# Weighing the values in quarters of four heads instead of halves of eight, and where those quarters stand in TensorE's order

## The chip, the cores and the metric

The kernel runs on the 8 cores of one Trainium2 chip. Each core computes 4 of the 32 batch entries and exchanges nothing with the others. A core has TensorE (PE, whose weight loads are shown as PEld), VectorE (DVE), ScalarE (ACT), GpSimd (POOL) and a DMA queue on SyncE (SP). The metric is the device time of the slowest core in microseconds (us).

## The reference, cut to what matters

```python
def masked_attn(q, k, v, valid_keys):
    scores = jnp.einsum('bhqd,bhkd->bhqk', q, k) / math.sqrt(HD)
    scores = jnp.where(valid_keys[:, None, None, :], scores, jnp.finfo(scores.dtype).min)
    return jnp.einsum('bhqk,bhkd->bhqd', jax.nn.softmax(scores, axis=-1), v)
x = rmsnorm(tokens, attn_norm_w)                              # B, S, D = 4, 128, 128 on a core
scale, shift = jnp.split(modulation @ film_w.T + film_b, 2, axis=-1)
x = x * (1.0 + 0.1 * jnp.tanh(scale))[:, None, :] + shift[:, None, :]
q, k, v = jnp.split(x @ qkv_w.T + qkv_b, 3, axis=-1)          # 16 heads of 8 numbers each
q, k = (apply_rope(q), apply_rope(k))
tokens = tokens + merge_heads(masked_attn(q, k, v, valid)) @ out_w.T + out_b
query, src = rmsnorm(tokens, sq_norm_w), rmsnorm(seq_tokens, s_norm_w)
cq, ck, cv = query @ wq.T + bq, src @ wk.T + bk, src @ wv.T + bv            # split into heads
update = (merge_heads(masked_attn(cq, ck, cv, valid)) @ mha_out_w.T + mha_out_b) * valid_rows
gate = jax.nn.sigmoid(jnp.concatenate([tokens, update], axis=-1) @ gate_w.T + gate_b)
tokens = tokens + gate * update
g, val = jnp.split(rmsnorm(tokens) @ gu_w.T + gu_b, 2, axis=-1)
return tokens + jax.nn.silu(g) * val @ down_w.T + down_b
```

## The kernel before

A core has 4 batch entries, and each has two attentions: one over its own tokens (SELF) and, once that is added, one over the side sequence (CROSS). That makes 8 **units** n = 0 to 7: 0 to 3 are SELF of the entries 0 to 3, 4 to 7 are CROSS. A unit has 16 heads in four **quarters** j = 0 to 3 of four heads each. Every engine has one instruction stream that is written out by hand, and semaphores tie the streams together; no scheduler changes the order.

For a quarter, TensorE makes the scores twice. The first time (into the banks `ps_a`, lines L301 and L319) they lie with the queries on the partitions, so that DVE can take each row's maximum (`maxima`, L862). POOL splits the maxima into bf16 parts (`split_tops`), TensorE turns them (`turn_tops`, L334) and ACT keeps them (`keep_top`, L703). The second time (into `ps_b`, lines L311 and L325) the scores lie with the keys on the partitions, the maximum is already subtracted by a product with the turned maxima (L311), and ACT takes the exponential of a whole quarter in one instruction of 128x512 (`exps`, L697), from `ps_b` into `probs`. Then `weigh` (L349) multiplies `probs` with the values, one head to a column tile of 32 columns of the array, four column tiles side by side. Values lie in `v_pad` with 26 columns to a head and a column of ones, which makes the sum of the exponentials. Two heads, j = 0 and j = 1, add up into the same 32 rows of `ps_o`, one in rows 0 to 7 and one in rows 8 to 15. `divide` on DVE (L870 to L880) takes `ps_o`, divides, and writes `att`.

TensorE's program is a row of 17 **bursts**, `burst(k)`, k = 0 to 16. Up to burst 15, a burst makes first scores of two quarters and second scores of two others in turns, on four row tiles of 32 rows; the last does second scores alone. An even burst k = 4, 6, 8 and so on does the second scores of quarters 0 and 1 of unit (k-2)/2, the odd one behind it those of quarters 2 and 3. Between bursts stand other products:

- behind an even burst (in the text: a **short gap**) the product with the output weights (`out_product`, L361) of the unit before, and what else there is: in gap 4 (behind burst 4) the cross keys (`dense("ck")`, L267), in gap 6 the cross values (`values("cv")`, L262), in gap 8 one bias product (L366), in gap 10 nothing;
- behind an odd burst (a **long gap**) `turn_tops` of the unit after, `weigh` of the unit in two halves r = 0 and r = 1 with `turn_root` (L376) between them, and the cross queries (`dense("cq")`, L267 `norm,wm`). The half r = 0 waits for the exponentials of quarters 0 and 1, the half r = 1 for those of 2 and 3, since `weigh` waits for `exp_done` up to 2(r+1) quarters.

In the middle of the odd bursts 5 to 11, after two of its four heads, stands `mean_square` (L370), which waits for a square that ACT makes (L712) of a sum that DVE makes (L887) of `out_product`. From burst 12 on the order is a list written out by hand, in which the products behind the cross attention (`out_mo`, `gate_product`, `squares_3`, `root_3`, `hidden_units`, `down`) stand between the last bursts and the last halves of `weigh`.

## Time and profile before

| what | value |
|---|---|
| median of the runs before | 88.04 us (2 runs, 87.98 to 88.11) |
| the profiled execution | 88.2 us |
| its span on the slowest core, from the first to the last instruction | 86.4 us (the 8 cores: 85.5 to 86.4) |
| busy: PE, PEld, DVE, ACT, POOL | 77.5, 59.4, 52.5, 45.3, 28.7 us |

The profile shows one execution. Times in its rows count from the span's start; some 1.8 us of the execution's time lie outside the span. A matmul row gives its start, how long it is in flight, and its number of passes: one fp32 matmul of the program is two passes, so that a half of eight matmuls reads x16.

### The profile page before, as it was taken

What the parts mean: (1) busy time and instruction counts of PE and PEld (TensorE: products, weight loads), DVE (VectorE), ACT (ScalarE), POOL (GpSimd) and SP (SyncE); (2) the same over time, 40 slices, a digit from 0 to 9 for tenths busy, and PEclk for the clock granted to TensorE, in tenths of its full rate; (3) what the DMA queues carried; (4) which work ended last, traced back from release to release, by engine and by line L of the source; (5) the groups of instructions that cost most, each with busy time, mean ns of one, the idle gap of its engine ahead of it and who ended that gap; (6) DMA issues with size and microseconds to landing.
All of it is one profiled execution on the core that took longest, in us unless ns stands there. A gap on an engine that the chain in (4) does not pass through costs nothing.

```text
span 86.4 us, 2711 instructions; the slowest of 8 cores (85.5 to 86.4 us)
## 1 busy us (share of the span) xinstructions
PE 77.5 (90%) x1111; PEld 59.4 (69%) x1111; DVE 52.5 (61%) x132; ACT 45.3 (52%) x116; POOL 28.7 (33%) x63
## 2 busy tenths in 40 slices
PE   3927999799989999999999999798899999999970
PEld 1306695588958658868667567666786779889950
DVE  4510659899567478577777676677701677648340
ACT  2801728657798773772572572873628825521200
POOL 7940052666900225525524624604201300340000
PEclk9999999999999999999999999999999999999998
DMA  1654796600000000000000000000000000100111
GB/s 35 123 114 163 147 280 224 213 0 8 4 8 0 4 8 0 0 8 0 0 0 8 0 4 8 0 0 8 0 0 0 8 0 0 30 0 8 30 30 30
DMA packets 2484, 3.24 MB, mean 37 GB/s; under 512 B 412, under 2 KB 1820, under 8 KB 2472
## 3 DMA queue, kind: packets, MB, share of 16 engines
q1 hardware_dynamic: 2184, 2.99, 12.9%
q10 hardware_dynamic: 288, 0.08, 0.9%
q8 instruction: 9, 0.15, 0.7%
q14 instruction: 3, 0.02, 0.1%
HBM read 2.80 MB, written 0.26 MB: 35 GB/s over the span
## 4 chain that ended last, share of the span: by engine, by line
PE 70%; ACT 12%; DMA 7%; issue 5%; DVE 4%; SPq 0%; DVEq 0%
PE ps_a L319 10%; ACT probs L697 8%; DMA we<-w_early 7%; PE ps_g L256 7%; PE ps_o L349 7%; PE ps_b L325 5%; PE ps_g L399 4%; PE ps_g L319 4%; PE ps_g L267 4%; PE ps_g L413 3%; PE ps_a L301 3%; PE ps_b L232 2%; PE ps_b L399 2%; PE ps_g L262 2%; PE ps_b L311 2%
## 5 line engine op out<-in xcount | busy, mean ns | idle before, releaser
L697 ACT ACTIVATE probs<-ps_b 128x512 f32<-128x512 f32 x30 | 16.7, 595 | 12.2 <-PE ps_b L325 12.2
L325 PE MATMUL ps_b<-by_head,keys 32*128 32x128 f32 x240 | 17.7, 274 | 0.0
L862 DVE TENSOR_REDUCE top<-ps_a 128x4 f32<-128x512 f32 x21 | 13.9, 684 | 5.9 <-PE ps_a L319 3.2
L319 PE MATMUL ps_a<-keys,by_head 32*128 32x128 f32 x168 | 17.0, 275 | 0.0
L325 PEld LDWEIGHTS ps_b<-by_head,keys 32*128 32x128 f32 x240 | 16.2, 186 | 0.0
L319 PEld LDWEIGHTS ps_a<-keys,by_head 32*128 32x128 f32 x168 | 15.7, 186 | 0.2
L349 PE MATMUL ps_o<-probs,v_pad 128*32 128x128 f32 x256 | 10.3, 279 | 0.7 <-ACT probs L697 0.2
L541 POOL TENSOR_TENSOR rt<-ms,minus_half 128x1 f32<-128x1 f32 x8 | 4.4, 552 | 18.4 <-ACT ms L708 18.4
L319 PE MATMUL ps_g<-keys,by_head 32*128 32x128 f32 x72 | 10.1, 274 | 0.0
L319 PEld LDWEIGHTS ps_g<-keys,by_head 32*128 32x128 f32 x72 | 9.3, 186 | 0.1
L349 PEld LDWEIGHTS ps_o<-probs,v_pad 128*32 128x32 f32 x256 | 6.0, 109 | 2.9 <-ACT probs L697 1.8
L591 POOL TENSOR_TENSOR by_head<-cross_q,col 128x512 f32<-128x512 f32 x4 | 4.5, 1126 | 10.0 <-ACT cross_q L690 10.0
L862 DVE TENSOR_REDUCE top<-ps_g 128x4 f32<-128x512 f32 x9 | 6.2, 685 | 2.4 <-PE ps_a L319 2.4
L311 PE MATMUL ps_b<-top_t,ones_mask 32*128 32x512 bf16 x30 | 7.2, 385 | 0.4
L232 PE MATMUL ps_b<-warm 128*128 128x512 bf16 x13 | 6.1, 631 | 1.3 <-POOL warm L609 1.3
L256 PE MATMUL ps_g<-xm,we 128*128 128x128 f32 x32 | 6.0, 357 | 0.6 <-ACT xm L671 0.6
L256 PEld LDWEIGHTS ps_g<-xm,we 128*128 128x128 f32 x32 | 5.4, 260 | 1.6 <-issue 1.5
L870 DVE STREAM_TRANSPOSE turned<-ps_o 128x256 f32<-128x256 f32 x8 | 3.6, 450 | 4.4 <-PE ps_o L349 4.4
L301 PE MATMUL ps_a<-ones_mask,pick 32*128 32x512 bf16 x21 | 6.1, 384 | 0.0
L703 ACT ACTIVATE top_t<-ps_g 128x512 bf16<-128x512 bf16 x8 | 4.8, 602 | 1.1 <-PE ps_g L334 1.1
L605 POOL CAST top_part<-top 128x16 bf16<-128x16 f32 x8 | 2.0, 254 | 9.2 <-DVE top L862 8.9
L545 POOL TENSOR_TENSOR rt<-ms,minus_half 128x2 f32<-128x2 f32 (+1 forms) x3 | 2.4, 813 | 7.2 <-ACT ms L741 6.3
(174 smaller groups left out, 162.1 us busy)
## 6 DMA issues: line engine op xcount, KB each, us to landing
wl<-w_late SPq DMA_DIRECT2D x1, 960.0 KB, 6.6
x_in<-x_tok SPq DMA_DIRECT2D x2, 128.0 KB, 2.3
we<-w_early SPq DMA_DIRECT2D x1, 256.0 KB, 5.2
s_in<-side_tok SPq DMA_DIRECT2D x1, 256.0 KB, 3.3
wm<-w_mid SPq DMA_DIRECT2D x1, 256.0 KB, 3.5
x_t<-x_feat SPq DMA_DIRECT2D x1, 256.0 KB, 4.6
out<-result SPq DMA_DIRECT2D x4, 64.0 KB, 1.6
we<-w_early SPq DMA_DIRECT2D x1, 128.0 KB, 5.8
```

The costliest lines, as they stand in the source:

```text
L232: pe.matmul(ps_b[k % 2][:, :], warm[:, 0:128], warm[:, :], start=True, stop=True)
L256: mm = pe.matmul(to[:, of(i)], we[:, w, :], xm[:, of(b)], start=True, stop=True)
L301: pe.matmul(bank_of_a(n, j)[:, :].rearrange("q (h k) -> q h k", h=HT), pick[rows, :], ones_mask[rows, of(b)].unsqueeze(1).to_broadcast([QU ...
L311: pe.matmul(bank_of_b(n, j)[:, :], ones_mask[rows, of(b)], top_t[rows, n % 2, :], start=True, stop=False)
L319: mm = pe.matmul(bank_of_a(n, j)[:, of(h)], by_head[ph][rows, b, h, :], keys[ph][rows, of(b)], start=False, stop=h == HT - 1)
L325: mm = pe.matmul(bank_of_b(n, j)[:, of(h)], keys[ph][rows, of(b)], by_head[ph][rows, b, h, :], start=False, stop=h == HT - 1)
L349: mm = pe.matmul(ps_o[32 * c:32 * c + 32, u * 256:(u + 1) * 256].rearrange("p (b r q) -> p r b q", r=2, q=32)[:, r], v_pad[ph][:, b, at:at ...
L399: mm = pe.matmul(to[:, of(j)], wl[:, at + j, :], norm3[:, of(b)], start=False, stop=j == CH - 1)
L591: pool.tensor_tensor(by_head[CROSS][:, b, :, :], cross_q[:, of(b)].unsqueeze(1).to_broadcast([D, HT, S]), col[:, C_HEAD:C_HEAD + HT].unsqu ...
L697: act.activation(probs[:, n % 2, j * HT * S:(j + 1) * HT * S], bank_of_b(n, j)[:, :], ACT.Exp, scale=SCALE).then_inc(exp_done, 1)
L703: act.activation(top_t[:, n % 2, :], src[:, :].bitcast(BF16)[:, 0:HT * S], ACT.Copy).then_inc(taken_sem(("top", n)), 1)
L862: dve.tensor_reduce(top[:, n, HT * j:HT * (j + 1)], bank_of_a(n, j)[:, :].rearrange("p (h k) -> p h k", h=HT), AX.X, ALU.max, negate=True) ...
```

## The change

`weigh` now takes a range of quarters. A quarter i takes the four heads 4i to 4i+3, each in a column tile of its own, and waits only for its own exponential, `exp_done` up to i+1. Quarters 0 and 1 add up into the same rows of `ps_o`, and so do 2 and 3. Each pair of heads that shares 32 rows is thereby another one, and the order of the weights' rows (`kept`, on the host) and the columns of ones in `v_pad` (two POOL memsets of as many elements as before) follow that. In the order of TensorE, quarter 0 of units 1 to 4 moves from the long gap into the short gap before it, right behind `out_product` and ahead of `ck`, `cv` and the bias product; quarter 1 stays where the first half stood, and quarters 2 and 3 stand where the second half stood. Unit 0 keeps its place. In the list behind burst 12 the quarters of units 5 to 7 are spread likewise.

```diff
-            def weigh(n, r):
+            def weigh(n, first, last=None):
                 ph, b = divmod(n, NB)
                 u = n % 2
-                if r == 0:
-                    taken(pe, "v" if ph == SELF else "cv")
-                    wait(pe, o_taken, n)
-                pe.wait_ge(exp_done, NQ * n + 2 * (r + 1))
-                for j in range(2):
-                    for c in range(4):
-                        h = 8 * r + 2 * c + j
+                for i in range(first, (first if last is None else last) + 1):
+                    if i == 0:
+                        taken(pe, "v" if ph == SELF else "cv")
+                        wait(pe, o_taken, n)
+                    pe.wait_ge(exp_done, NQ * n + i + 1)
+                    r, j = divmod(i, 2)
+                    for c in range(HT):
+                        h = HT * i + c
                         at = 26 * h - 8 * j
                         mm = pe.matmul(
...
-                if r == 1:
-                    mm.then_inc(pv_done, 1)
+                    if i == NQ - 1:
+                        mm.then_inc(pv_done, 1)
...
                     if n >= -1:
-                        weigh(n + 1, 0)
+                        weigh(n + 1, 0 if n < 0 else 1, 1)
                     if 0 <= n < NB:
                         turn_root(("r2", n), 2, n)
                     if n >= -1:
-                        weigh(n + 1, 1)
+                        weigh(n + 1, 2, 3)
...
                 if 0 <= n < NB:
                     out_product(n)
+                    weigh(n + 1, 0)
...
             out_mo(0, G0)
+            weigh(5, 0)
             gate_product(0, G1)
             burst(13)
             turn_tops(6, G0)
-            weigh(5, 0)
+            weigh(5, 1)
             squares_3(0, G1)
-            weigh(5, 1)
+            weigh(5, 2, 3)
             burst(14)
             out_mo(1, G0)
             root_3(0, G1)
+            weigh(6, 0)
...
             hidden_units(0, 0, G1)
+            weigh(6, 1)
             burst(15)
             turn_tops(7, G0)
-            weigh(6, 0)
             squares_3(1, G2)
+            weigh(6, 2)
             burst(16)
-            weigh(6, 1)
+            weigh(6, 3)
             hidden_units(0, 1, G0)
+            weigh(7, 0)
             root_3(1, G2)
-            weigh(7, 0)
+            weigh(7, 1, 2)
             out_mo(2, B0)
-            weigh(7, 1)
+            weigh(7, 3)
...
-    kept = np.arange(D).reshape(2, 4, 2, HD).transpose(1, 0, 2, 3).reshape(-1)
+    kept = np.arange(D).reshape(2, 2, 4, HD).transpose(2, 0, 1, 3).reshape(-1)
```

In the new file L349 is L351, L361 is L363, L366 is L368, L370 is L372, L376 is L378, L384 and L386 are L386 and L388, L395 and L399 are L397 and L401. Three places in TensorE's order follow, each before and after. Names in brackets are the semaphores that a row waits for; a row of `ps_o` is `weigh`.

Short gap 4, before: `out_product`, the cross keys, and the start of burst 5.

```order
L361 MATMUL ps_g<-att,wm 128x128 [waits att_set,bank1_emptied]
L267 MATMUL ps_g<-side_t,wm 128x512 [waits bank0_emptied]
L301 MATMUL ps_a<-ones_mask,pick 128x512 [waits self_heads_masked,heads_by_act,max_done,k_summed,mask_set]
L301 MATMUL ps_a<-ones_mask,pick 128x512 [waits max_done]
L311 MATMUL ps_b<-top_t,ones_mask 128x512 [waits exp_done] x2
```

After:

```order
L363 MATMUL ps_g<-att,wm 128x128 [waits att_set,bank1_emptied]
L351 MATMUL ps_o<-probs,v_pad 32x4x32 [waits exp_done,o_taken,bank1_emptied]
L351 MATMUL ps_o<-probs,v_pad 32x4x32 x3
L267 MATMUL ps_g<-side_t,wm 128x512 [waits bank0_emptied]
L301 MATMUL ps_a<-ones_mask,pick 128x512 [waits self_heads_masked,heads_by_act,max_done,k_summed,mask_set]
L301 MATMUL ps_a<-ones_mask,pick 128x512 [waits max_done]
L311 MATMUL ps_b<-top_t,ones_mask 128x512 [waits exp_done] x2
```

The four matmuls of unit 1's quarter 0, with their wait for the exponential, now stand between `out_product` and the cross keys.

Long gap 5, before: `turn_tops`, the two halves of unit 1 with `turn_root` between them, and the cross queries.

```order
L334 MATMUL ps_g<-eye_b,top_part 128x128 [waits top_split,bank0_emptied]
L334 MATMUL ps_g<-eye_b,top_part 128x128 x3
L349 MATMUL ps_o<-probs,v_pad 32x4x32 [waits exp_done,o_taken,bank1_emptied]
L349 MATMUL ps_o<-probs,v_pad 32x4x32 x7
L376 MATMUL ps_g<-eye,rt 128x128 [waits root2_set,bank1_emptied]
L349 MATMUL ps_o<-probs,v_pad 32x4x32 [waits exp_done]
L349 MATMUL ps_o<-probs,v_pad 32x4x32 x7
L267 MATMUL ps_g<-norm,wm 128x128 [waits bank0_emptied,bank1_emptied]
L301 MATMUL ps_g<-ones_mask,pick 128x512 [waits max_done,bank0_emptied]
```

After:

```order
L334 MATMUL ps_g<-eye_b,top_part 128x128 [waits top_split,bank0_emptied]
L334 MATMUL ps_g<-eye_b,top_part 128x128 x3
L351 MATMUL ps_o<-probs,v_pad 32x4x32 [waits exp_done]
L351 MATMUL ps_o<-probs,v_pad 32x4x32 x3
L378 MATMUL ps_g<-eye,rt 128x128 [waits root2_set,bank1_emptied]
L351 MATMUL ps_o<-probs,v_pad 32x4x32 [waits exp_done]
L351 MATMUL ps_o<-probs,v_pad 32x4x32 x3
L351 MATMUL ps_o<-probs,v_pad 32x4x32 [waits exp_done]
L351 MATMUL ps_o<-probs,v_pad 32x4x32 x3
L267 MATMUL ps_g<-norm,wm 128x128 [waits bank0_emptied,bank1_emptied]
```

Twelve matmuls are left of the sixteen, and the last eight are two groups with a wait each.

The list behind burst 14, before: `out_mo(1)`, `root_3(0)`, `gate_product(1)`, `hidden_units(0, 0)`, burst 15, `turn_tops(7)` and the first half of unit 6.

```order
L267 MATMUL ps_g<-att,wl 128x128 [waits bank0_emptied,att_set]
L376 MATMUL ps_g<-eye,rt 128x128 [waits root3_set,bank1_emptied]
L384 MATMUL ps_g<-t,wl 128x128 [waits bank2_emptied,max_done]
L386 MATMUL ps_g<-upd,wl 128x128 [waits bank0_emptied]
L395 MATMUL ps_g<-gu_part 128x512 [waits gu_step,bank1_emptied]
L399 MATMUL ps_g<-norm,wl 128x128 [waits bank1_emptied]
L399 MATMUL ps_g<-norm,wl 128x128 x3
L311 MATMUL ps_b<-top_t,ones_mask 128x512 [waits exp_done] x2
L325 MATMUL ps_b<-by_head,keys 128x128 x8
L334 MATMUL ps_g<-eye_b,top_part 128x128 [waits top_split,bank0_emptied]
L334 MATMUL ps_g<-eye_b,top_part 128x128 x3
L349 MATMUL ps_o<-probs,v_pad 32x4x32 [waits exp_done,o_taken,bank0_emptied]
```

After:

```order
L267 MATMUL ps_g<-att,wl 128x128 [waits bank0_emptied,att_set]
L378 MATMUL ps_g<-eye,rt 128x128 [waits root3_set,bank1_emptied]
L351 MATMUL ps_o<-probs,v_pad 32x4x32 [waits exp_done,o_taken,bank0_emptied]
L351 MATMUL ps_o<-probs,v_pad 32x4x32 x3
L386 MATMUL ps_g<-t,wl 128x128 [waits bank2_emptied,max_done]
L388 MATMUL ps_g<-upd,wl 128x128 [waits bank0_emptied]
L397 MATMUL ps_g<-gu_part 128x512 [waits gu_step,bank1_emptied]
L401 MATMUL ps_g<-norm,wl 128x128 [waits bank1_emptied]
L401 MATMUL ps_g<-norm,wl 128x128 x3
L351 MATMUL ps_o<-probs,v_pad 32x4x32 [waits exp_done]
L351 MATMUL ps_o<-probs,v_pad 32x4x32 x3
L311 MATMUL ps_b<-top_t,ones_mask 128x512 [waits exp_done] x2
```

Two quarters of unit 6 have moved ahead of burst 15, one ahead of `gate_product(1)` and one behind `hidden_units(0, 0)`; nothing of unit 6 is left between `turn_tops(7)` and `squares_3(1)`.

## Rows read from the trace of the kernel before

**Rows 1.** The page, busy us (share) xinstructions by engine:

```profile
PE 77.5 (90%) x1111; PEld 59.4 (69%) x1111; DVE 52.5 (61%) x132; ACT 45.3 (52%) x116; POOL 28.7 (33%) x63
```

**Rows 2.** Chain that ended last: start us, us, what; long gap 5, then behind burst 15:

```profile
31.16 0.60 ACT probs L697
31.81 0.64 PE ps_o L349 x16
...
65.02 0.49 ACT top_t L703
```

**Rows 3.** Timeline of PE, long gap 5: start us, us in flight, what, xpasses:

```profile
31.40 0.32 PE L376 MATMUL ps_g<-eye,rt 128*128 128x128 f32 x1
31.81 0.64 PE L349 MATMUL ps_o<-probs,v_pad 128*32 128x128 f32 x16
32.39 0.48 PE L267 MATMUL ps_g<-norm,wm 128*128 128x128 f32 x2
```

**Rows 4.** The same view, first 0.23 us of that second half:

```profile
31.81 0.42 PE L349 MATMUL ps_o<-probs,v_pad 128*32 128x128 f32 x8
```

**Rows 5.** Timeline of DVE, long gap 5:

```profile
31.79 0.34 DVE L892 SCALAR_TENSOR_TENSOR norm<-t,col,ps_g 128x128 f32<-128x128 f32 x1
```

**Rows 6.** Timeline of PE, long gap 3 (unit 0):

```profile
25.07 0.65 PE L349 MATMUL ps_o<-probs,v_pad 128*32 128x128 f32 x16 [0.24 <-ACT probs L697]
```

**Rows 7.** Timeline of PE, short gap 4 and burst 5:

```profile
27.45 0.49 PE L361 MATMUL ps_g<-att,wm 128*128 128x128 f32 x2
27.77 1.02 PE L267 MATMUL ps_g<-side_t,wm 128*128 128x512 f32 x2
28.73 0.39 PE L301 MATMUL ps_a<-ones_mask,pick 32*128 32x512 bf16 x2
...
28.95 0.27 PE L319 MATMUL ps_a<-keys,by_head 32*128 32x128 f32 x2
...
29.53 0.38 PE L370 MATMUL ps_g<-mean_col,sq 128*128 128x1 f32 x2
```

**Rows 8.** The page, exponentials: count | busy us, mean ns of one | idle before:

```profile
L697 ACT ACTIVATE probs<-ps_b 128x512 f32<-128x512 f32 x30 | 16.7, 595 | 12.2 <-PE ps_b L325 12.2
```

**Rows 9.** Timeline of ACT, short gaps 4, 6 and 8:

```profile
27.63 1.09 ACT L697 ACTIVATE probs<-ps_b 128x512 f32<-128x512 f32 x2 [0.39 <-PE ps_b L325]
...
34.20 1.09 ACT L697 ACTIVATE probs<-ps_b 128x512 f32<-128x512 f32 x2 [0.92 <-PE ps_b L325]
...
40.80 1.09 ACT L697 ACTIVATE probs<-ps_b 128x512 f32<-128x512 f32 x2 [0.92 <-PE ps_b L325]
42.30 0.31 ACT L712 ACTIVATE sq<-t 128x128 f32<-128x128 f32 x1 [0.41 <-DVE t L887]
```

**Rows 10.** Timeline of PE, short gap 6:

```profile
34.37 1.06 PE L262 MATMUL ps_g<-wm,side_t 128*128 128x128 f32 x8
35.36 0.39 PE L301 MATMUL ps_a<-ones_mask,pick 32*128 32x512 bf16 x1
```

**Rows 11.** Timeline of PE, short gap 8 and burst 9:

```profile
40.97 0.28 PE L366 MATMUL ps_g<-col,wl 128*128 128x1 f32 x2
41.18 0.39 PE L301 MATMUL ps_g<-ones_mask,pick 32*128 32x512 bf16 x1
...
41.47 0.86 PE L311 MATMUL ps_b<-top_t,ones_mask 32*128 32x512 bf16 x2
...
42.70 0.38 PE L370 MATMUL ps_g<-mean_col,sq 128*128 128x1 f32 x2
```

**Rows 12.** Timeline of PE, the list behind burst 14:

```profile
62.91 0.39 PE L311 MATMUL ps_b<-top_t,ones_mask 32*128 32x512 bf16 x2
...
65.56 0.87 PE L311 MATMUL ps_b<-top_t,ones_mask 32*128 32x512 bf16 x2
...
67.84 0.39 PE L395 MATMUL ps_g<-gu_part 128*128 128x512 bf16 x1
...
70.72 0.49 PE L384 MATMUL ps_b<-t,wl 128*128 128x128 f32 x2
```

More of the change, by code:

```diff
@@ L624, in _ @@
             for ph in range(2):
-                heads = v_pad[ph][:, :, :].rearrange("t b (n c) -> t (b n) c", c=52)
-                pool.memset(heads[:, :, 16:17], 1.0).then_inc(pads_set, 1)
-                pool.memset(heads[:, :, 35:36], 1.0).then_inc(pads_set, 1)
+                heads = v_pad[ph][:, :, :].rearrange("t b (r j c w) -> t (b r) j c w", j=2, c=HT, w=26)
+                pool.memset(heads[:, :, 0, :, 16:17], 1.0).then_inc(pads_set, 1)
+                pool.memset(heads[:, :, 1, :, 9:10], 1.0).then_inc(pads_set, 1)
             pool.wait_ge(pads_set, 5)
```

## The prediction

> **What bounds the kernel now.** I read the busy times first. TensorE is busy for 77.5 us, far ahead of DVE and ACT [rows 1], so a wait of TensorE is rare, and what counts is where it waits and for whom. The chain of waits says where: in the long gap it goes from burst 5 through the exponential of the last quarter to the second half of `weigh`, and only then on to TensorE's next product [rows 2]. Long gaps 7, 9 and 11 repeat these rows within 0.02 us. So the long gap ends on ACT and on what TensorE has to do behind ACT's last exponential; work that TensorE does ahead of that exponential is free there. The next question is what a quarter costs and what else waits in each gap; that is read from the timelines of PE, ACT and DVE, gap by gap.
>
> **Price of a quarter.** A half of `weigh` holds TensorE from 31.81 to the start of the next product at 32.39, 0.58 us [rows 3]. Its first 8 passes are in flight for 0.42, all 16 for 0.64 [rows 3, 4]; the second 8 passes therefore add 0.22, and a pass of four column tiles stands 0.11 behind the one before. A quarter alone then holds TensorE for 0.58 - 0.22 = 0.36 us, and two quarters in one go for 0.58. Cutting a half in two, with other work between, costs 0.14. The number of matmuls and their shapes are unchanged, and the two memsets of POOL write as many elements as before; these edits cost nothing.
>
> **The long gaps.** The exponential of quarter 3 ends at 31.16 + 0.60 = 31.76, and TensorE takes up 0.05 later [rows 2]. Before, a whole half follows (0.58); afterwards quarter 3 alone (0.36), since quarter 2 needs only its own exponential, which ends some 0.5 earlier (two in 1.09 us, [rows 9]), and quarter 1 alone leaves `turn_root` 0.22 earlier than its 31.40 [rows 3]. TensorE would be free at 31.81 + 0.36 = 32.17 instead of 32.39. What is late next is DVE: the cross queries need `norm2`, which ends at 31.79 + 0.34 = 32.13 [rows 5], so they could start at 32.18 with the same 0.05. I take 0.20 for each of the four gaps 5, 7, 9 and 11. If `turn_root` does not move (its root comes from POOL), it ends near 31.61, quarters 2 and 3 run from about 31.72 for 0.58, and the gap gives only 0.09; more than 0.22 it cannot give, as quarter 3 stays behind its exponential. In gap 3 there is no cross query, and the second half waited 0.24 for ACT with nothing to do [rows 6]; quarter 2 now runs in that wait: 0.22. Together -1.02 us (bounds -1.10 and -0.36).
>
> **Short gaps 4 and 6.** Here quarter 0 stands behind a wait. In gap 4 the first of the two exponentials starts at 27.63 [rows 9], takes 0.595 [rows 8] and reaches TensorE at 28.27. Before, `out_product` at 27.45 was followed by the cross keys at 27.77, which need no exponential and held TensorE until burst 5 at 28.73 [rows 7]: 0.96 us that covered ACT's work. Queued behind quarter 0 are now the cross keys, and behind these the whole of burst 5. TensorE stands idle from 27.77 to 28.27, weighs until 28.63, does the cross keys until 29.59: burst 5 starts 0.86 later. A part comes back: `mean_square` stands in the burst at 29.53, although four passes of 0.11 after the heads' start at 28.95 it could have stood at 29.39 [rows 7]; it waited 0.14 for ACT's square, which does not move, and no longer does. Net +0.72. Gap 6 is the same with the cross values: exponential from 34.20 [rows 9], at TensorE at 34.85, quarter until 35.21 instead of a start at 34.37 [rows 10], +0.84, less about 0.12 by the same wait: +0.72. Together +1.44. The bounds for each are 0, as in the next gaps, and 0.86.
>
> **Short gaps 8 and 10.** Nothing long stands here. In gap 8 the exponential reaches TensorE at 40.80 + 0.595 + 0.05 = 41.45 [rows 8, 9]; the quarter ends at 41.81, the bias product (0.21 before the first mask, [rows 11]) at 42.02. Masks of 0.22 (28.73 to 28.95, [rows 7]) and four passes of 0.11 bring `mean_square` to 42.68. Before, TensorE also waited in this gap: the second mask of second scores was in flight until 41.47 + 0.86, so it had started near 41.94, and `mean_square` stood at 42.70, held by ACT's square, 42.30 + 0.31 [rows 9, 11]. So the quarter fits beside waits that are there anyway. Gap 10, without the bias product, has more room. I take 0, with 0.14 each as the upper bound.
>
> **The list behind burst 12.** In gap 12 a quarter is put behind `out_mo(0)`, beside a wait for ACT, at 0 to 0.36; in gap 13, a long gap, 0.22 comes back as in gap 3. I take 0 for the pair, since that stretch waits on both sides (bounds -0.22 and +0.14). Behind burst 14, quarter 0 of unit 6 stands beside the wait of `gate_product(1)` for ACT, near 0; quarter 1 stands behind `hidden_units(0, 0)`, straight before burst 15, with nothing to hide it: burst 15 at 62.91 [rows 12] moves by 0.36 to 0.38. The half that is taken out behind burst 15 does not pay for that: burst 16 starts at 65.56 [rows 12], 0.05 after `keep_top` of ACT ends at 65.02 + 0.49 [rows 2], and that instruction hangs on ACT's steps behind burst 15, not on `weigh`. So burst 16 keeps the 0.38. Behind it, one quarter of unit 6 is left instead of a half (-0.22), and unit 7 stands in three groups instead of two (+0.14) before `gate_product(2)` at 70.72 [rows 12]. +0.30 (bounds 0 and +0.6).
>
> **Sum.** -1.02 + 1.44 + 0 + 0 + 0.30 = +0.72 us on the profiled execution's 88.2. Its span of 86.4 and the 1.8 around it change by nothing else. That execution lies 0.16 above the median of the runs, 88.04, and I put the sum on the median: 88.8 us.
>
> The order shows 8 more groups of `weigh` than before, and each group starts and ends next to products on another cut of the array. The rows above show 0.14 for each such cut [rows 3, 4]. The Trainium skill, page "TensorEngine Tiling (Array Packing)", section "Tiling Modes", says that changing the tiling mode drains the TensorE; by that rule alone the 8 groups would cost 8 x 0.14 = 1.1 us on TensorE, wherever they stand. By the rows some of these drains stand beside waits, and the sum counts only the others.
>
> **Rivals.** (a) The other side, faster: gaps 4 and 6 behave like gap 8, and quarter 0 fits beside waits of burst 5 and 7. Then -1.02 + 0.30 = -0.72, 87.3 us. For it: in gaps 8 and 10 exactly that holds. Against it: before burst 5 only 0.14 of waiting shows. It decides from the point where each of the two gaps costs less than 0.36 instead of 0.72. (b) The change does nothing that can be seen: the idle time ahead of quarter 0 is filled after all, and gaps 4 and 6 cost a bare quarter each. Then -1.02 + 0.72 + 0.30 = 0, 88.0 us. Against it: in the trace the products start in the order in which they are written, and the exponential does not end earlier. (c) The long gaps give nothing: the cross queries start 0.26 after `norm2` ends [rows 3, 5], and if that distance belongs to DVE's answer and not to `weigh`, they start at 32.39 whatever stands ahead. Then only gap 3 gives its 0.22: -0.22 + 1.44 + 0.30 = +1.52, 89.6 us. Against it: 0.05 is what ACT's answer takes. (d) No drain is hidden: the quarters of gaps 8, 10, 12 and 14 pay 0.14 each. +0.72 + 0.56 = +1.28, 89.3 us. This is where the page's rule would lead.
>
> **How the numbers follow.** I give the forecast 0.58, with 88.4 to 89.3 as its own range (the long gaps at -0.8, or gap 6 dearer, at the one end, the bounds of the list at the other); (a) 0.12, (b) 0.12, (c) 0.10, (d) 0.06, others 0.02. From 87.3, case (a), to 89.4 the range leaves out (c) and little else. Two per cent, about what a measurement of this kernel can tell from no change, is 1.76 us: below 86.28 nothing here leads, 0.02; above 89.80 lie the upper ends of (c) and (d), 0.06; the rest, 0.92, lies within.
>
> **What would show it.** In the profile after: the cross keys of gap 4 start about 0.85 later behind `out_product`, with TensorE idle for 0.5 ahead of quarter 0; burst 5 has no wait ahead of `mean_square`; the cross queries of gap 5 start about 0.4 behind the end of the last exponential instead of 0.63; gaps 8 and 10 keep their length from burst to `mean_square`; burst 15 stands behind a lone quarter, and burst 16 still 0.05 behind `keep_top`. The prediction is wrong if gap 4 keeps its length, or if the long gaps get shorter by more than 0.22.

## The result and the profile after

| kernel | median | runs |
|---|---|---|
| before, in the same jobs | 88.15 us (87.81 to 88.73) | 10 |
| after | 91.19 us (90.63 to 92.56) | 11 |

The ratio is 1.0315, with a 95% interval of 1.0276 to 1.0354: the change makes the kernel 3%, or 2.8 us, slower. (All ratios here are taken from the executions in which neither die was slowed, the medians from all.) The forecast was 88.8 us; its own range ended at 89.3, the next at 89.4, and two per cent above it at 89.80. The result lies above all of them.

The first view is that of the cores, then the page's busy times, which answer to [rows 1]:

```profile
core 1: 90.1 us, clock 0.981
...
core 3: 87.8 us, clock 1.000
```

```profile
PE 79.8 (89%) x1111; PEld 59.9 (67%) x1111; DVE 52.8 (59%) x132; ACT 45.7 (51%) x116; POOL 28.4 (31%) x63
```

The profiled execution of after took 92.0 us; its cores 0 and 1 had a granted clock of only 0.62 and 0.57 from 68 to 72 us. So I read core 3, which kept the full clock, against core 3 of before (span 85.8); the other five cores that kept it there agree with core 3 within 0.04 us in every row of the table below. Counts of instructions are those of before. The chain does not tell where the time went, but the distance from burst to burst does. Measured from the first mask product of burst k (L301, from burst 15 on L311) to that of the next, on a core at full clock of each kernel, in us:

| from burst to burst | before | after | in place (e1) | bank (e2) | late (e3) | list filled (e9) | best (e12) |
|---|---|---|---|---|---|---|---|
| 3 to 4 (long) | 3.70 | 3.48 | 3.48 | 3.49 | 3.48 | 3.48 | 3.48 |
| 4 to 5 (short) | 2.50 | 3.55 | 2.50 | 3.55 | 2.85 | 3.55 | 2.50 |
| 5 to 6 (long) | 4.07 | 4.02 | 4.05 | 3.91 | 4.02 | 4.02 | 3.94 |
| 6 to 7 (short) | 2.56 | 3.59 | 2.53 | 3.59 | 2.89 | 3.59 | 2.54 |
| 7 to 8 (long) | 4.04 | 4.02 | 4.02 | 3.91 | 4.02 | 4.02 | 3.91 |
| 8 to 10 | 6.57 | 6.83 | 6.55 | 6.72 | 6.55 | 6.83 | 6.44 |
| 10 to 12 | 6.57 | 6.55 | 6.55 | 6.44 | 6.55 | 6.55 | 6.44 |
| 12 to 13 | 2.82 | 3.14 | 2.82 | 3.14 | 3.14 | 3.14 | 2.82 |
| 13 to 14 (long) | 3.31 | 3.22 | 3.22 | 3.22 | 3.22 | 3.22 | 3.22 |
| 14 to 15 | 4.24 | 4.63 | 4.28 | 4.63 | 4.63 | 4.28 | 4.28 |
| 15 to 16 | 2.65 | 2.83 | 2.65 | 2.83 | 2.83 | 2.83 | 2.65 |
| 16 to the end | 20.83 | 20.72 | 20.83 | 20.71 | 20.69 | 20.72 | 20.61 |

From burst 0 to the end, after is 2.7 us longer. (The spans of the two cores differ by only 2.0, since core 3 of after reached burst 0 earlier, at 12.85 instead of 13.56, ahead of everything that the change touches.) Gaps 4 and 6 give +1.0 each, 8 gives +0.3, 12 gives +0.3, the list behind burst 14 gives +0.5, and the long gaps give back only gap 3's 0.22, gap 13's 0.09 and 0.02 to 0.05 in each of the others.

Short gap 4 of after, timeline of PE, answers to [rows 7]:

```profile
25.94 0.49 PE L363 MATMUL ps_g<-att,wm 128*128 128x128 f32 x2
26.86 0.43 PE L351 MATMUL ps_o<-probs,v_pad 128*32 128x128 f32 x8 [0.43 <-ACT probs L704]
27.22 1.13 PE L267 MATMUL ps_g<-side_t,wm 128*128 128x512 f32 x2
28.28 0.39 PE L301 MATMUL ps_a<-ones_mask,pick 32*128 32x512 bf16 x2
...
28.50 0.27 PE L319 MATMUL ps_a<-keys,by_head 32*128 32x128 f32 x2
...
29.04 0.38 PE L372 MATMUL ps_g<-mean_col,sq 128*128 128x1 f32 x2
```

The quarter is a row of 8 passes with a wait ahead of it, and the cross keys start 1.28 behind `out_product`, where it was 0.32. Timeline of ACT in the same kernel, short gap 4 and long gap 5, answers to [rows 9] and [rows 2]:

```profile
26.12 1.08 ACT L704 ACTIVATE probs<-ps_b 128x512 f32<-128x512 f32 x2 [0.18 <-PE ps_b L325]
...
30.18 1.08 ACT L704 ACTIVATE probs<-ps_b 128x512 f32<-128x512 f32 x2 [0.46 <-PE ps_b L325]
31.16 0.61 ACT L710 ACTIVATE top_t<-ps_g 128x512 bf16<-128x512 bf16 x1
```

The first of the two exponentials of 0.595 [rows 8] ends at 26.715; the quarter starts 0.145 later. Long gap 5, timelines of PE and of DVE, answer to [rows 3] and [rows 5]:

```profile
30.70 0.32 PE L378 MATMUL ps_g<-eye,rt 128*128 128x128 f32 x1
30.95 0.80 PE L351 MATMUL ps_o<-probs,v_pad 128*32 128x128 f32 x16
31.91 0.46 PE L267 MATMUL ps_g<-norm,wm 128*128 128x128 f32 x2 [0.15 <-ACT top_t L710]
```

```profile
31.30 0.34 DVE L899 SCALAR_TENSOR_TENSOR norm<-t,col,ps_g 128x128 f32<-128x128 f32 x1
```

The last exponential ends at 30.18 + 1.08 = 31.26, so the last quarter starts near 31.31 and leaves TensorE free at 31.67, as forecast. `norm2` ends at 31.64. The cross queries still start only at 31.91: what they wait for is `keep_top` of ACT, which ends at 31.16 + 0.61 = 31.77. The same instruction in before, timeline of ACT:

```profile
31.64 0.61 ACT L703 ACTIVATE top_t<-ps_g 128x512 bf16<-128x512 bf16 x1
```

It ended at 32.25, and the cross queries started 0.14 later, at 32.39 [rows 3]. The first half of the same gap (timeline of PE) shows when TensorE itself would have been free:

```profile
30.83 0.65 PE L349 MATMUL ps_o<-probs,v_pad 128*32 128x128 f32 x16
```

It held TensorE for 0.57, to 31.40 [rows 3], so the second half, from 31.81, let go at 32.38. Before the change `keep_top` and the second half ended together, within 0.01 us; whatever is cut off the half only uncovers `keep_top`. The cross queries of after start 0.65 behind the end of the last exponential (31.91 and 31.26), where it was 0.63 and 0.4 was forecast.

### The profile page after: what moved, and what is told of

Read it like the earlier page. It is cut to its first block, busy times and chain, and to the rows that moved or that the text cites. A ratio compares the mean times of both kernels' runs of the same rounds, so it can differ in the third digit from the quotient of the medians.

```text
span 90.1 us, 2711 instructions; the slowest of 8 cores (87.8 to 90.1 us)
## 1 busy us (share of the span) xinstructions
PE 79.8 (89%) x1111; PEld 59.9 (67%) x1111; DVE 52.8 (59%) x132; ACT 45.7 (51%) x116; POOL 28.4 (31%) x63
## 4 chain that ended last, share of the span: by engine, by line
PE 70%; ACT 10%; DMA 6%; issue 5%; DVE 4%; SPq 1%; DVEq 0%
PE ps_a L319 10%; PE ps_o L351 8%; DMA eye<-tables 6%; PE ps_g L256 6%; ACT probs L704 6%; PE ps_b L325 5%; PE ps_g L401 4%; PE ps_g L319 4%; PE ps_g L267 4%; PE ps_a L301 4%; PE ps_g L415 3%; PE ps_g L262 2%; PE ps_b L232 2%; PE ps_b L401 2%; PE ps_g L372 2%
## 5 line engine op out<-in xcount | busy, mean ns | idle before, releaser
L325 PE MATMUL ps_b<-by_head,keys 32*128 32x128 f32 x240 | 18.2, 283 | 0.0
L325 PEld LDWEIGHTS ps_b<-by_head,keys 32*128 32x128 f32 x240 | 17.0, 195 | 0.0
L351 PE MATMUL ps_o<-probs,v_pad 128*32 128x128 f32 x256 | 12.8, 287 | 2.2 <-ACT probs L704 2.2
L351 PEld LDWEIGHTS ps_o<-probs,v_pad 128*32 128x32 f32 x256 | 5.4, 109 | 6.2 <-issue 3.4
L311 PE MATMUL ps_b<-top_t,ones_mask 32*128 32x512 bf16 x30 | 6.5, 394 | 0.0
L301 PE MATMUL ps_a<-ones_mask,pick 32*128 32x512 bf16 x21 | 5.8, 385 | 0.0
L401 PEld LDWEIGHTS ps_g<-norm,wl 128*128 128x128 f32 x32 | 4.4, 197 | 0.2
```

Source lines behind the costliest of these rows:

```text
L301: pe.matmul(bank_of_a(n, j)[:, :].rearrange("q (h k) -> q h k", h=HT), pick[rows, :], ones_mask[rows, of(b)].unsqueeze(1).to_broadcast([QU ...
L311: pe.matmul(bank_of_b(n, j)[:, :], ones_mask[rows, of(b)], top_t[rows, n % 2, :], start=True, stop=False)
L325: mm = pe.matmul(bank_of_b(n, j)[:, of(h)], keys[ph][rows, of(b)], by_head[ph][rows, b, h, :], start=False, stop=h == HT - 1)
L351: mm = pe.matmul(ps_o[32 * c:32 * c + 32, u * 256:(u + 1) * 256].rearrange("p (b r q) -> p r b q", r=2, q=32)[:, r], v_pad[ph][:, b, at:at ...
L401: mm = pe.matmul(to[:, of(j)], wl[:, at + j, :], norm3[:, of(b)], start=False, stop=j == CH - 1)
```

## The experiments

All kernels compute the whole reference. Each median is compared with the kernel before on the same chip.

**e1, quarters in place.** The quarters and their own waits stay, the order of before comes back.

```diff
-                        weigh(n + 1, 0 if n < 0 else 1, 1)
+                        weigh(n + 1, 0, 1)
...
-                    weigh(n + 1, 0)
...
-            weigh(6, 1)
             burst(15)
             turn_tops(7, G0)
+            weigh(6, 0, 1)
             squares_3(1, G2)
-            weigh(6, 2)
             burst(16)
-            weigh(6, 3)
+            weigh(6, 2, 3)
...
```

Units 5 and 7 and quarter 0 of unit 6 go back in the same way.

> The new weigh, with a wait for each quarter, in the old places: quarters 0 and 1 where the first half stood, 2 and 3 where the second stood, in the loop and in the list. Nothing moves into a short gap. Forecast's view (the long gap ends with quarter 3, DVE just behind): gap 3 gives 0.22, each of the gaps 5, 7, 9, 11 gives 0.1 to 0.2, gap 13 0.2, so 87.0 to 87.4 us. Theory K (the cross queries wait for keep_top on ACT, which must empty the bank they are put in) and theory N (they wait for norm2 on DVE): gap 3 gives 0.22, gaps 5 to 11 give 0.0 to 0.05, so 87.6 to 87.9 us.

Measured: 88.05 against 88.30, ratio 0.9957 (0.9923 to 0.9991). Long gaps 5 and 7 get 0.02 shorter, and so does each of the steps from 8 to 10 and from 10 to 12; gap 3 gives 0.22 and gap 13 0.09. So own exponentials alone give next to nothing where there are cross queries, and the loss is all in where the quarters stand.

**e2, another bank.** After, with the cross queries in the bank of `turn_root` instead of that of `turn_tops`.

```diff
-                        dense(("cq", n), wm[:, W_CQ, :], norm2[:, of(n)])
+                        dense(("cq", n), wm[:, W_CQ, :], norm2[:, of(n)], 1, held_at[("r2", n)][0])
```

> The changed kernel, with one thing else: the cross queries go into the bank of turn_root, which norm2 empties, instead of the bank of turn_tops, which keep_top empties. Theory K: the long gaps 5, 7, 9 and 11 get 0.15 to 0.25 us shorter each, against the changed kernel -0.6 to -1.0 us. Theory N (norm2 on DVE sets their start): no change within 0.1 us.

Measured: 91.56 against 88.30, ratio 1.0365 (1.0287 to 1.0442). The median shows no gain over after, so what the trace gains is not shown in the runs; in its profile cores 6 and 7 lost clock. On core 1, at full clock, each long gap is 0.11 shorter than in after, less than expected. Timelines of PE, ACT and DVE there:

```profile
31.36 0.80 PE L351 MATMUL ps_o<-probs,v_pad 128*32 128x128 f32 x16
32.20 0.46 PE L267 MATMUL ps_g<-norm,wm 128*128 128x128 f32 x2
```

```profile
31.57 0.60 ACT L710 ACTIVATE top_t<-ps_g 128x512 bf16<-128x512 bf16 x1
```

```profile
31.71 0.34 DVE L899 SCALAR_TENSOR_TENSOR norm<-t,col,ps_g 128x128 f32<-128x128 f32 x1
```

The cross queries now start 0.03 behind `keep_top` (32.17), too soon to be its answer (0.05 at the least), and 0.15 behind `norm2` (32.05). The bank was the bound, and DVE is the next one, 0.11 further on.

**e3, quarter 0 late.** After, with quarter 0 behind the cross keys, the cross values and the bias product.

```diff
                     out_product(n)
-                    weigh(n + 1, 0)
...
+                if 0 <= n < NB:
+                    weigh(n + 1, 0)
```

> The changed kernel, with quarter 0 in the short gaps behind the cross keys, the cross values and the bias product instead of ahead of them. Theory W (the loss of gaps 4 and 6 is TensorE's idle time ahead of quarter 0): the idle time of about 0.5 to 0.6 us goes, the quarter's own 0.36 and 0.1 in the product behind it stay; gaps 4 and 6 get 0.5 to 0.6 us shorter each, against the changed kernel -1.0 to -1.2 us. Rival P (a lone quarter is dear wherever it stands, by the changes of the array's cut): less than 0.2 us each.

Measured: 90.58 against 88.30, ratio 1.0162 (1.0051 to 1.0273), from four runs between 89.2 and 90.8, too few for the size. In the trace gaps 4 and 6 fall by 0.70 each, more than the 0.5 to 0.6 expected, and gap 8 by 0.3. Timeline of PE, core 2:

```profile
26.96 0.49 PE L363 MATMUL ps_g<-att,wm 128*128 128x128 f32 x2
27.28 1.02 PE L267 MATMUL ps_g<-side_t,wm 128*128 128x512 f32 x2
28.23 0.43 PE L351 MATMUL ps_o<-probs,v_pad 128*32 128x128 f32 x8
28.59 0.39 PE L301 MATMUL ps_a<-ones_mask,pick 32*128 32x512 bf16 x2
```

With the exponential covered, the quarter costs its bare 0.36 from 28.23 to 28.59, and the cross keys hold TensorE for 0.95 again instead of 1.06. Of the 1.05 that gap 4 lost in after, 0.70 thus came from the place: 0.60 of idle time ahead of the quarter (`out_product` starts at 25.94 and takes 0.32, the quarter starts at 26.86), and 0.10 in the cross keys. Where those 0.10 arise shows in the weight loads of the cross keys, in after and then in e3:

```profile
27.22 0.30 PEld L267 LDWEIGHTS ps_g<-side_t,wm 128*128 128x128 f32 x2 [0.20 <-issue]
```

```profile
27.17 0.30 PEld L267 LDWEIGHTS ps_g<-side_t,wm 128*128 128x128 f32 x2
```

In e3 the load starts 0.11 ahead of the first pass (27.28), beside `out_product`; in after, behind the quarter, it starts with the pass (27.22).

**e4 and e8, one part each.** e4 has after's loop with e1's list (the first edit, a part of it); e8 has e1's loop with after's list (the second).

```diff
-            weigh(6, 1)
             burst(15)
             turn_tops(7, G0)
+            weigh(6, 0, 1)
             squares_3(1, G2)
-            weigh(6, 2)
             burst(16)
-            weigh(6, 3)
+            weigh(6, 2, 3)
```

```diff
-                        weigh(n + 1, 0 if n < 0 else 1, 1)
+                        weigh(n + 1, 0, 1)
...
-                    weigh(n + 1, 0)
```

> The loop of the changed kernel (quarter 0 in the short gaps up to 10), and the list behind burst 12 in the old order, in halves as pairs of quarters. By the lengths from burst to burst of the two profiles the list carries +0.32 -0.09 +0.39 +0.18 -0.11 = +0.7 us of the loss and the loop +2.0: against the kernel before +1.9 to +2.2 us. Rival: the list is also where the clock falls in some executions and so carries half of the loss or more; then +1.4 us or less.

> The other half of e4_loop_only: the loop with the quarters in their old places, the list behind burst 12 as in the changed kernel. By the lengths from burst to burst +0.7 us from burst 12 on and -0.25 in the loop. Theory H: in every profile with this list one or two cores fell to the half clock between 64 and 72 us, in none with the old list; so some cores show the same here, and the time is +1.2 to +1.8 us against the kernel before. Rival: the clock falls because of the whole kernel's longer idle times; then no core falls here, and the time is +0.4 to +0.6 us.

Measured: e4 89.99 against 88.30, ratio 1.0195 (1.0134 to 1.0255); e8 89.44 against 88.16, ratio 1.0109 (1.0054 to 1.0165). The lengths of each part are those it has in after, so the two add up. The traces give the list about 0.7 us (+0.32, +0.35, +0.18, -0.11 on e1); the runs give it more (by the ratios of e8 and e1, 1.3 us), and in e8's profile cores 0, 2 and 6 lost clock between 64 and 72 us, in e4's none did.

**e9, the list filled.** After, with quarter 1 of unit 6 behind `turn_tops(7)`, where TensorE waits.

```diff
             hidden_units(0, 0, G1)
-            weigh(6, 1)
             burst(15)
             turn_tops(7, G0)
+            weigh(6, 1)
             squares_3(1, G2)
             weigh(6, 2)
```

> The changed kernel with quarter 1 of unit 6 put back behind turn_tops(7), where TensorE stood idle, instead of ahead of burst 15. From burst 14 to 15 0.36 to 0.39 us shorter, from 15 to 16 as before the change (2.65) or up to 0.1 more; -0.4 to -0.5 us by the profile. Theory H: the idle time behind burst 15 is what lets the clock fall, so no core falls between 64 and 72 us, and the measured gain is larger than the profile's, -0.8 to -1.2 us. Rival: cores still fall, and the gain is that of the profile or is lost in it.

Measured: 90.58 (90.52 to 90.73) against 88.16, ratio 1.0281 (1.0249 to 1.0312). Burst 14 to 15 falls from 4.63 to 4.28; 15 to 16 keeps 2.83, where 2.65 to 2.75 was expected, since quarter 2 still stands behind `squares_3(1)`. No core lost clock between 64 and 72 us. By stretches of core 1 of after, then of e9 (length, busy time of PE, PEld, DVE, ACT, POOL, granted clock, DMA):

```profile
66.00:68.00 2.00, 1.45 (x23) 0.94 (x19) 0.00 (x0) 1.58 (x4) 0.00 (x0) 1.00 0.00 0
68.00:70.00 2.00, 2.00 (x34) 1.79 (x36) 0.69 (x1) 0.83 (x3) 0.91 (x2) 0.53 0.03 8
70.00:72.00 2.00, 2.00 (x25) 1.30 (x22) 0.72 (x3) 1.64 (x4) 0.00 (x0) 0.61 0.00 0
```

```profile
66.00:68.00 2.00, 1.80 (x27) 1.00 (x29) 0.00 (x0) 2.00 (x5) 0.00 (x0) 1.00 0.00 0
68.00:70.00 2.00, 2.00 (x48) 1.66 (x42) 1.16 (x3) 1.39 (x5) 0.91 (x2) 1.00 0.03 8
```

After's core has 0.55 us of idle time in the first stretch and is at about half the clock in the next two; e9's has 0.20 and keeps it. But all eight cores of after stand idle for 0.55 to 0.61 us between 64 and 68 us, and six of them keep the clock. So the hole behind burst 15 does not decide alone, and that it plays a part is not shown by one profile each. Where the clock fell, burst 16 to the end took 22.2 us instead of 20.7. The runs do not show the gain of 0.8 to 1.2 us that theory H expected either: after and e9 differ by 0.6 us in their medians and by 0.3 in their ratios, and the trace gives 0.35 without the clock.

**e7, the order of the waits.** After, with the wait for the exponential written ahead of the two others of a quarter 0.

```diff
                 for i in range(first, (first if last is None else last) + 1):
+                    pe.wait_ge(exp_done, NQ * n + i + 1)
                     if i == 0:
                         taken(pe, "v" if ph == SELF else "cv")
                         wait(pe, o_taken, n)
-                    pe.wait_ge(exp_done, NQ * n + i + 1)
```

> The changed kernel with the waits of a quarter written in another order, the exponential first, so that the exponential is the wait that the matmul carries itself and the two others, long fulfilled, stand ahead of it. Theory: quarter 0 starts 0.14 behind its exponential because two waits stand between; it now starts 0.05 behind it, and each of the gaps 4, 6, 8 and 12 gets 0.09 shorter: -0.35 us against the changed kernel by the profile. Rival: 0.14 is what a change of the array's cut costs behind an idle engine; then nothing moves.

Measured: 90.57 against 88.16, ratio 1.0236 (1.0189 to 1.0283). Gaps 4, 6, 8, 10 and 12 are each 0.09 shorter than in after; gap 10's comes back in burst 11. Timelines of ACT and PE, gap 4 on core 6:

```profile
26.45 1.08 ACT L704 ACTIVATE probs<-ps_b 128x512 f32<-128x512 f32 x2 [0.18 <-PE ps_b L325]
```

```profile
26.27 0.49 PE L363 MATMUL ps_g<-att,wm 128*128 128x128 f32 x2
27.10 0.43 PE L351 MATMUL ps_o<-probs,v_pad 128*32 128x128 f32 x8 [0.34 <-ACT probs L704]
27.46 1.13 PE L267 MATMUL ps_g<-side_t,wm 128*128 128x512 f32 x2
```

The exponential ends at 27.045 and the quarter starts 0.055 later. Of the 0.145 of after, 0.09 thus comes from the order of the waits: in after the late wait stands in an instruction of its own ahead of the quarter, in e7 the quarter's first weight load carries it. The cross keys keep their longer 1.13.

**e5, in place with the other bank.** e1 with the edit of e2.

```diff
-                        dense(("cq", n), wm[:, W_CQ, :], norm2[:, of(n)])
+                        dense(("cq", n), wm[:, W_CQ, :], norm2[:, of(n)], 1, held_at[("r2", n)][0])
```

> Quarters in the old places, as in e1_in_place, and the cross queries in the bank of turn_root. By the profile of e2_bank the long gaps lose 0.11 us each when keep_top is out of the way, and norm2 is next, 0.15 ahead of the cross queries. Theory K: gaps 5, 7, 9 and 11 are 0.08 to 0.12 shorter than in e1_in_place; with gap 3 -0.6 to -0.7 us against the kernel before, 87.5 us. Rival: a bank that two products take in turns delays something else (out_product takes its bank next), and the time is that of e1_in_place.

Measured: 87.46 against 88.16, ratio 0.9885 (0.9841 to 0.9928). Up to gap 13 its lengths are those of the table's last column: long gaps 5 and 7 are 0.11 shorter than in e1, the steps from 8 to 10 and from 10 to 12 by 0.11 to 0.12. That is some 0.45 us, and with gaps 3 and 13 a gain of 1.1% over before.

**e6, e10 and e13, `norm2` ahead of the second `maxima`.** If DVE is the bound after the bank, `norm2` can be made earlier. e6 is e2 with this edit, e10 is e5 with it.

```diff
-                for step in a_steps(k):
+                for i, step in enumerate(a_steps(k)):
                     maxima(*step)
+                    if i == 0 and not even and 0 <= n < NB:
+                        keep_norm2(n)
...
-                if not even and 0 <= n < NB:
-                    keep_norm2(n)
```

> The kernel of e2_bank, and on DVE norm2 between the two maxima of the long gap instead of behind both. Theory: in e2_bank norm2 is what the cross queries wait for last; with it earlier the long gap ends with quarter 3, and gaps 5, 7, 9, 11 get 0.05 to 0.11 shorter, to the 0.20 that was forecast (from burst to burst 4.07 before, 3.91 in e2_bank, 3.80 to 3.86 here). Rival: the second maxima and divide come later by what norm2 takes, out_product waits for divide, and the short gap loses what the long one gains.

> The kernel of e5_in_place_bank with norm2 between the two maxima. With quarter 0 in the long gap TensorE's own work there is 0.33 for turn_tops, 0.58 for quarters 0 and 1, 0.25 for turn_root and 0.58 for quarters 2 and 3, 1.74 us against the 1.78 of e2_bank's long gap; so it can give 0.04 us in each of four gaps at most: 0 to -0.15 us against e5_in_place_bank. Rival: divide comes later, and it is 0.1 to 0.4 us slower.

Measured: e6 92.47 against 88.11, ratio 1.0463 (1.0407 to 1.052); e10 90.64 against 88.11, ratio 1.0278 (1.024 to 1.0316). The loss is far beyond the 0.4 us that the rival of e10 allowed. The long gaps did fall (3.91 to 3.83 in e6), but `out_product` came late. Timelines of DVE, POOL and PE, e10, behind long gap 5:

```profile
29.65 1.00 DVE L877 TENSOR_TENSOR quotient<-turned,inverse 128x128 f32<-128x128 f32 x1
```

```profile
29.46 1.04 POOL L593 TENSOR_TENSOR by_head<-cross_q,col 128x512 f32<-128x512 f32 x1 [2.35 <-ACT cross_q L692]
```

```profile
31.14 0.46 PE L363 MATMUL ps_g<-att,wm 128*128 128x128 f32 x2 [0.94 <-DVE att L882]
```

The same quotient in before, on DVE:

```profile
33.29 0.29 DVE L875 TENSOR_TENSOR quotient<-turned,inverse 128x128 f32<-128x128 f32 x1
```

Earlier cross queries make POOL's `by_head` start ahead of DVE's quotient, and the quotient then takes 1.00 instead of 0.29: it ends 0.15 behind `by_head`. The Trainium skill, page "SBUF — State Buffer", section "Who interferes with whom", says that a DVE instruction with two inputs in SBUF contends with a GpSimd instruction that reads SBUF, and that the order of issue decides who blocks; the rows agree. e13 tests it: e10 with POOL's `by_head` waiting for the quotient.

```diff
+                pool.wait_ge(quotient_set, b + 2)
```

> The kernel of e10_in_place_bank_norm, and on POOL the masking of the cross queries (by_head, L591 before) waits until DVE's quotient of the unit in work is done. Theory S: in e10 the quotient took 1.00 us instead of 0.29 because POOL's masking had started 0.19 ahead of it, and all that e10 lost hangs on that; here the quotient takes 0.29 again, short gaps 6, 8, 10 and 12 get back their 0.85 to 1.0 us, and the time is that of e5_in_place_bank, 87.0 to 87.5 us. Rival: the second maxima, which norm2 pushes back, delays divide, and the loss stays: 90 us or more.

Measured: 87.64 against 88.09, ratio 0.9942 (0.9924 to 0.9959). Timelines of DVE and PE, core 1:

```profile
30.94 0.44 DVE L873 STREAM_TRANSPOSE turned<-ps_o 128x256 f32<-128x256 f32 x1
...
31.71 0.29 DVE L878 TENSOR_TENSOR quotient<-turned,inverse 128x128 f32<-128x128 f32 x1
```

```profile
32.49 0.46 PE L363 MATMUL ps_g<-att,wm 128*128 128x128 f32 x2 [0.24 <-DVE att L883]
```

The quotient takes 0.29 again and nearly all of e10's loss is gone, so it was this collision. It is still no better than e5: burst 6 to 7 takes 2.81 instead of 2.54 there, which is more than the 0.02 that each long gap gains. That is the rival of e13, at a smaller size: `divide` (its first step is the transpose above) now comes straight behind the second `maxima`, 0.03 us ahead of the first mask of burst 6 (30.97), where it is 0.31 ahead in e5, and `out_product` waits for it.

**e12, e5 with the list mended.** Quarter 0 of unit 6 goes behind `root_3(0)`, and 1 and 2 ahead of `squares_3(1)`.

```diff
             root_3(0, G1)
+            weigh(6, 0)
...
             turn_tops(7, G0)
-            weigh(6, 0, 1)
+            weigh(6, 1, 2)
             squares_3(1, G2)
             burst(16)
-            weigh(6, 2, 3)
+            weigh(6, 3)
```

> The kernel of e5_in_place_bank, and in the list only the moves of unit 6 that its profile makes cheap: quarter 0 beside the wait of gate_product(1), quarters 1 and 2 behind turn_tops(7) and ahead of squares_3(1), quarter 3 behind burst 16. From burst 14 to 15 +0.0 to +0.05, from 15 to 16 unchanged, behind burst 16 0.22 less: -0.1 to -0.2 us against e5_in_place_bank. Rival: the end is set by divide and the chain behind out_mo, and the 0.22 do not show. Theory H: no core falls between 64 and 72 us, since quarters stand behind turn_tops(7).

Measured: 86.97 (86.91 to 87.16) against 88.11, ratio 0.9877 (0.9847 to 0.9907), the lowest median of all kernels here, though by the ratios it cannot be told from e5 (0.9885). Timeline of PE, core 1, around burst 16, which answers to [rows 12]:

```profile
62.68 0.85 PE L351 MATMUL ps_o<-probs,v_pad 128*32 128x128 f32 x16
63.47 0.38 PE L372 MATMUL ps_g<-mean_col,sq 128*128 128x1 f32 x2
63.80 0.87 PE L311 MATMUL ps_b<-top_t,ones_mask 32*128 32x512 bf16 x2
...
65.49 0.43 PE L351 MATMUL ps_o<-probs,v_pad 128*32 128x128 f32 x8
65.85 0.39 PE L397 MATMUL ps_g<-gu_part 128*128 128x512 bf16 x1
```

Burst 15 to 16 stays at 2.65, and one quarter stands behind burst 16 instead of two: 0.22 less to the end.

## Why the prediction was wrong

The sum was +0.72, and the traces show +2.7. Neither of the prediction's two signs of being wrong came up: it had none for long gaps that keep their length, nor for a short gap that costs more than forecast. By its own steps:

- **Long gaps 5, 7, 9 and 11: -0.20 each, measured -0.02 to -0.05 (e1, in which the bursts are unchanged: -0.02). Wrong.** The quarter behind the last exponential took 0.36, and TensorE was free when forecast. The step that failed is "what is late next is DVE". The cross queries go into the bank that `turn_tops` filled and `keep_top` has to empty; the row in the order, with its wait for `bank0_emptied`, said so ahead of the prediction, and `keep_top` ended 0.14 ahead of the cross queries in before. e1 and e2 show it. Rival (c) had this outcome for the long gaps, with another cause: it took the 0.26 behind `norm2` for DVE's answer. About 0.7 us of the miss. (The weaker bound given for the long gaps, -0.36, is 4 x 0.09 and leaves gap 3 out; with it, it is -0.58.)
- **Gap 3: -0.22. Right** (3.70 to 3.48).
- **Short gaps 4 and 6: +0.72 each, measured +1.0. The mechanism is right, three sizes are wrong.** The cross keys stand behind the wait and the quarter, as said, but the quarter answers 0.145 behind its exponential and not 0.05 (e7: 0.09 of that is the order of its waits); the cross keys behind it hold TensorE for 1.06 instead of 0.96 (e3 has 0.95); and `mean_square` gives back 0.04 in gap 4 and nothing in gap 6, not 0.14 and 0.12, since from the heads' start to `mean_square` it takes 0.54 without any wait, where 0.58 was [rows 7]; in burst 7 it stood 0.77 behind the mask before and after. 0.3 for each gap, 0.6 of the miss. The price of a lone quarter, 0.36, was right to the row.
- **Gap 8: 0, measured +0.26. Wrong; gap 10: 0, right.** The same three sizes, in the rows of after, PE, gap 8:

```profile
42.04 0.43 PE L351 MATMUL ps_o<-probs,v_pad 128*32 128x128 f32 x8 [0.43 <-ACT probs L704]
42.40 0.38 PE L368 MATMUL ps_g<-col,wl 128*128 128x1 f32 x2
42.71 0.39 PE L301 MATMUL ps_g<-ones_mask,pick 32*128 32x512 bf16 x1
...
43.48 0.38 PE L372 MATMUL ps_g<-mean_col,sq 128*128 128x1 f32 x2
```

  The bias product takes 0.31 to the first mask and not 0.21 [rows 11], and `mean_square` stands 0.77 behind the mask and not 0.66. The slack there was real but was 0.02, with nothing left for 0.3.
- **Gaps 12 and 13: 0 for the pair, measured +0.32 and -0.09.** The sum, +0.23, lies outside the bounds of the pair. The quarter in gap 12 stands on the path (e1: 2.82 again), near the upper bound of its price. In gap 13 quarter 2 does not run beside the exponential of quarter 3, as it does in gap 3, because it stands behind `squares_3(0)`, which waits for ACT's square (after, PE):

```profile
58.67 0.38 PE L372 MATMUL ps_g<-mean_col,sq 128*128 128x1 f32 x2 [0.27 <-ACT sq L735]
```

- **List behind burst 14: +0.30, measured +0.46.** Burst 15 moves by 0.39 (0.36 to 0.38 forecast), and what stands behind burst 16 gives back 0.11 (0.08 forecast). The step that failed is "burst 16 keeps 0.05 behind `keep_top`". Rows of after, PE, then ACT:

```profile
66.44 0.38 PE L372 MATMUL ps_g<-mean_col,sq 128*128 128x1 f32 x2 [0.55 <-ACT sq L735]
66.75 0.43 PE L351 MATMUL ps_o<-probs,v_pad 128*32 128x128 f32 x8
67.11 0.69 PE L311 MATMUL ps_b<-top_t,ones_mask 32*128 32x512 bf16 x2
```

```profile
66.28 0.59 ACT L710 ACTIVATE top_t<-ps_g 128x512 bf16<-128x512 bf16 x1
```

  Quarter 2 stands behind `squares_3(1)`, which waits 0.55 for ACT's square; then the quarter holds TensorE to 67.11, while `keep_top` had ended at 66.87. The wait that used to hide a half has nothing to hide any more.
- **The clock.** No term allowed for it. In the profiles of kernels with the new list, 1 to 3 of the 8 cores fell to the lower of TensorE's two levels (1.2 of 2.4 GHz) between 64 and 72 us (e9, which fills the hole, has none), which is about 1.5 us on such a core. It is not the list alone: in e10, with the old list, cores 2 and 4 fell between 43 and 48 us. What makes a core fall stays open. The miss does not need it: the ratio stands for 2.8 us, and a core that kept the clock there has 2.7.

The missed terms are 0.7 + 0.6 + 0.3 + 0.2 + 0.2 = 2.0 us, which is the difference between 0.72 and 2.7. Rivals (a) and (b) fell with gaps 4 and 6, which cost more than 0.72 each. Rival (d), that every cut pays 0.14, is not what happened either: the product behind a quarter takes 0.10 longer in gap 4 and in gap 8, but gap 10 pays nothing. The Trainium skill, page "TensorEngine Tiling (Array Packing)", section "Tiling Modes", says that a change of tiling mode drains TensorE; the later weight load behind a quarter (e3) fits that where the change stands on the path, and where a wait follows, as in gap 10, nothing of it is seen in the time.

## What to carry to other kernels

Before a gain is booked behind a wait, list every semaphore of the instruction that is to start earlier, the one that frees its output bank too, and read from the trace when each of them was released: the one that seems to come last may only be the one that you thought of. An instruction that is moved ahead of others on its engine brings its wait to all of them, and only idle time of the same stretch can pay for it; a slack of 0.02 us covers no error in three sizes of 0.1. When a half is cut, keep one piece where it covered a wait (e12), and write the waits in such an order that the instruction itself carries the one that is released last (here by writing it first, e7).

## What the runs showed of the hardware

- A late wait written behind others costs 0.145 us from ACT's end to the matmul's start; written first, 0.055 (after and e7). For the bank of the cross queries it is 0.14 too.
- An fp32 product of full width takes 0.10 longer behind a lone quarter than behind another full-width product (1.06 and 0.95 for the cross keys, after and e3): its weight load starts with its first pass instead of 0.11 ahead of it.
- A head start of POOL of 0.19 us turns DVE's quotient from 0.29 into 1.00 us (e10).
- On core 1 of after TensorE's granted clock was 1.00 from 64 to 68 us, with 0.55 us of idle time in the last 2 us, and then 0.53 and 0.61 until 72, mostly the lower level; on core 1 of e9, with 0.20 us of idle time, it stayed at 1.00. Six cores of after with as much idle time kept it, so what decides is not shown.
